# Context attention as one stream of steps: other places for the uses of a shared PSUM bank

### What is the reference?

```python
def _L1_xcond_ref(q, k, v, tau, delta, Wq, bq, Wk, bk, Wv, bv, Wo, bo):
    qh = (q @ Wq.T + bq).reshape(B, L, H, E)          # H = 16 heads of E = 16
    kh = (k @ Wk.T + bk).reshape(B, S, H, E)
    vh = (v @ Wv.T + bv).reshape(B, S, H, E)
    scores = jnp.einsum('blhe,bshe->bhls', qh, kh)
    scores = scores * tau[:, :, None, None] + delta[:, None, None, :]
    a = jax.nn.softmax(scale * scores, axis=-1)
    out = jnp.einsum('bhls,bshd->blhd', a, vh).reshape(B, L, D)
    return out @ Wo.T + bo
...
x = x + _L0_xcond_ref(_layernorm(x, axis=-1), ctx_1024, ctx_1024, ...)
x = x + _L0_ffn_ref(_layernorm(x, axis=-1), ...)
x = x + _L1_xcond_ref(_layernorm(x, axis=-1), ctx_1024, ctx_1024, ...)
```

### Which lines change?

No instruction is added or removed. The slots of the steps are changed, and with them the order in which each engine does them. Most projections, transposes and output products go to other units. In all jobs but the first, the first key half is projected 17 units ahead of the job instead of 56, behind the second query half, which moves from 9 to 23 units ahead. The two value projections move from 25 and 6 units ahead of the job to 8 and 15 units into it. The normalization's steps on VectorE are spaced differently.

```diff
         if l > 0:
-            for n, slot in enumerate((-122, -120)):
-                order.put(at + slot + 0.5, "stat1", j, n)
+            for n in range(2):
+                order.put(at - 130 + 4 * n + 0.5, "stat1", j, n)
             for n in range(8):
-                order.put(at - 118 + 2.5 * n + 0.5, "root1", j, n)
-            order.put(at - 98, "lift", j)
-            order.put(at - 97, "gain", j)
+                order.put(at - 122 + 2 * n + 0.5, "root1", j, n)
+            order.put(at - 104, "lift", j)
+            order.put(at - 103, "gain", j)
         if b == 0:
-            order.put(at - 60, "fold", j)
-        for n, slot in enumerate((-84, -82)):
-            order.put(at + slot + 0.5, "stat", j, n)
+            order.put(at - (117.1 if j else 60), "fold", j)
+        for n in range(2):
+            order.put(at - 84 + 3 * n + 0.5, "stat", j, n)
         for n in range(4):
-            order.put(at - 80 + 3 * n + 0.5, "root", j, n)
-        order.put(at - 66, "apply", j)
-        order.put(at - 64, "bias", j)
-        for c, (k_at, n_at, q_at, v_at) in enumerate(((-56, -43, -33, -25), (-12, -40, -9, -6))):
+            order.put(at - 78 + 2 * n + 0.5, "root", j, n)
+        order.put(at - 70, "apply", j)
+        order.put(at - 69, "bias", j)
+        k_slots = ((-58, -57), (-55, -54)) if j == 0 else ((-17.1, -16.1), (-6.3, -5.3))
+        for c, (k_at, n_at, q_at, v_at) in enumerate(zip(k_slots, (-43, -39.5), ((-32.5, -31.5), (-23.5, -22.5)),
+                                                         (8.5, 15.9))):
             order.put(at + n_at, "turn_n", j, c)
-            for kind, slot in (("k", k_at), ("q", q_at)):
+            for kind, slots in (("k", k_at), ("q", q_at)):
                 for i in range(DC):
-                    order.put(at + slot + i, kind + "mul", j, DC * c + i)
-                order.put(at + slot + 1.2, kind + "out", j, c)
-                order.put(at + slot + 1.3, kind + "split", j, c)
-                order.put(at + slot + 1.4, kind + "rows", j, c)
+                    order.put(at + slots[i], kind + "mul", j, DC * c + i)
+                for n, name in enumerate(("out", "split", "rows")):
+                    order.put(at + slots[-1] + 0.2 + 0.1 * n, kind + name, j, c)
             order.put(at + v_at, "v", j, c)
...
-            order.put(at + HG * NT * (g + 1) + 2.1, "turn", j, g)
-            order.put(at + LAG + 7 + 16 * g + 13.3, "select", j, g)
+            order.put(at + HG * NT * (g + 1) + 2.9, "turn", j, g)
+            order.put(at + LAG + 21 + 16 * g, "select", j, g)
...
-        for c in range(DC):
-            order.put(at + LAG + 45 + 32 * c + 0.3, "back", j, c)
-            order.put(at + (106, 112)[c] + 0.3, "outp", j, c)
+        for c, (b_at, o_at) in enumerate(((69, 117), (101, 119.3))):
+            order.put(at + b_at, "back", j, c)
+            order.put(at + o_at, "outp", j, c)
```

### Where does the old version spend its time?

The page is one execution under the profiler, slowest core; times in us unless marked ns, Lnnn a source line. Parts: engine busy times, 40 slices in busy tenths (PEclk is TensorE's granted clock), DMA queues, the critical chain, the costliest instruction groups (busy, mean ns, idle before and its releaser), DMA issues. The chain is left out here.

```text
span 2531.6 us, 25699 instructions
## 1 busy us (share of the span) xinstructions
PE 1878.7 (74%) x8310; PEld 1099.7 (43%) x8310; DVE 1196.3 (47%) x3710; ACT 703.9 (28%) x1052; POOL 469.1 (19%) x587
## 2 busy tenths in 40 slices
PE   6888888889988669755966596619999943333994
PEld 3232333233345325523542354217888842222773
DVE  4668778866645455545555554630101135552011
ACT  2465555555610131123112211302222210000220
POOL 3322322231000120022003101233112011112302
PEclk8999999999989678867977797759999975555997
DMA  5542232223021401150105021306565521112442
GB/s 157 62 61 39 39 45 33 39 39 52 1 61 57 52 15 58 31 53 28 56 22 51 28 69 23 37 14 218 179 199 190 172 69 34 34 33 82 151 132 77
DMA packets 175092, 176.64 MB, mean 70 GB/s; under 512 B 24038, under 2 KB 163179, under 8 KB 174959
## 3 DMA queue, kind: packets, MB, share of 16 engines
q1 hardware_dynamic: 163087, 157.37, 27.6%
q0 software_dynamic: 9440, 15.28, 2.3%
q10 hardware_dynamic: 2432, 2.36, 0.3%
HBM read 120.68 MB, written 15.07 MB: 54 GB/s over the span
## 5 line engine op out<-in xcount | busy, mean ns | idle before, releaser
L1892 DVE TENSOR_REDUCE ctxat_mx<-banks 128x1 f32<-128x512 f32 x512 | 335.1, 687 | 143.5 <-PE banks L1640 141.1
L1810 ACT ACTIVATE ctxat_probs<-banks 128x1024 f32<-128x1024 f32 x256 | 260.8, 1024 | 176.8 <-PE banks L1661 155.5
L1094 PE MATMUL banks<-mx_w,mx_hidden 128*128 128x256 f32 (+1 forms) x1120 | 251.2, 382 | 4.0 <-ACT mx_hidden L1107 1.2
L1082 PE MATMUL banks<-mx_xt,mx_w 128*128 128x256 f32 (+1 forms) x992 | 239.4, 400 | 9.1 <-DMA mx_b<-in_m_b 9.1
L1107 ACT ACTIVATE mx_hidden<-banks,mx_b 128x256 f32<-128x256 f32 (+1 forms) x248 | 121.0, 488 | 442.7 <-PE banks L1082 442.7
L1640 PE MATMUL banks<-ctxat_ks,ctxat_qs 99*128 99x512 bf16 x512 | 192.3, 393 | 60.1 <-DVE ctxat_mx L1892 57.0
L1094 PEld LDWEIGHTS banks<-mx_w,mx_hidden 128*128 128x128 f32 (+1 forms) x1120 | 202.8, 184 | 46.1 <-ACT mx_hidden L1107 10.1
L121 PE MATMUL banks<-ident,n 128*128 128x128 f32 x160 | 39.4, 428 | 237.9 <-DVE n L112 237.9
L1082 PEld LDWEIGHTS banks<-mx_xt,mx_w 128*128 128x128 f32 x992 | 191.4, 194 | 52.3 <-issue 14.4
L1661 PE MATMUL banks<-ctxat_qs,ctxat_ks 101*128 101x512 bf16 x512 | 156.0, 386 | 0.9 <-ACT ctxat_probs L1810 0.7
L1640 PEld LDWEIGHTS banks<-ctxat_ks,ctxat_qs 99*128 99x128 bf16 x512 | 49.7, 97 | 246.0 <-DVE ctxat_mx L1892 186.7
(11 more groups left out here) (424 smaller groups left out, 2866.4 us busy)
## 6 DMA issues: line engine op xcount, KB each, us to landing
mx_w<-in_m_w SPq DMA_DIRECT2D x62, 1024.0 KB, 7.0
ctxat_ks<-ctxat_kp SPq DMA_DIRECT2D x96, 128.0 KB
ctxat_qs<-ctxat_qp SPq DMA_DIRECT2D x96, 128.0 KB, 5.7
results<-mx_res SPq DMA_DIRECT2D x62, 128.0 KB, 1.7
cmix_wg<-in_gate_w SPq DMA_DIRECT2D x60, 128.0 KB, 2.2
cmix_wu<-in_up_w SPq DMA_DIRECT2D x60, 128.0 KB, 2.4
cmix_wd<-in_down_w SPq DMA_DIRECT2D x60, 128.0 KB, 2.4
at_ks<-at_kp SPq DMA_DIRECT2D x48, 128.0 KB, 5.4
```

The source lines that it names most:

```text
L1082: ins = nc.tensor.matmul(m.ps[:, 2 + n % 4, 0:rows], k["w1"][:, i % 2, c, f * P:(f + 1) * P], k["xt"][:, i % 2, c, :], start=(c == 0), sto ...
L1094: ins = nc.tensor.matmul(m.ps[0:tiles[t], 6 + u % 2, 0:D], k["hidden"][:, i % 2, f, starts[t]:starts[t] + tiles[t]], k["w2"][:, i % 2, f, ...
L1810: nc.scalar.activation(k["probs"][:, u % 4, :, :], m.ps[:, at:at + 2, :], ACT.Exp)\
L1892: v.tensor_reduce(k["mx"][:, g % 2, n // HG % NT, n % HG:n % HG + 1], m.ps[:, u % 2, :], AX_X, ALU.max)\
```

### How long did it take before?

| | before |
|---|---|
| time, median of 3 | 2526.7 us (2526.32 to 2527.8) |
| profiled execution | 2533.14 us, span 2531.6 us |
| TensorE matmul, whole span | 1878.7 us busy (74%) |
| VectorE / ScalarE / GpSimd | 1196.3 / 703.9 / 469.1 us busy |
| maxima on VectorE (L1892) | 512 times, 335.1 us, from 70.9 to 683.6 us |
| TensorE, 260 to 360 us | 87.38 of 100 us busy, granted clock 0.98 |
| VectorE, 260 to 360 us | 73.68 of 100 us busy |

### What did the forecast say?

The prediction took TensorE, in fixed order with short waits, as nearly the limit in context attention: 2526.7 - 30 + 38, about 2534 us, 8 in 10 between 2506 and 2556; slower by over 0.2% had 0.48.

### Faster or slower?

About level: a run takes 0.46% more time than it did.

The changed kernel took 2538.58 us (median of 5 runs, 2535.72 to 2540.05), the kernel before 2526.32 us (5 runs): ratio 1.0046, 95% interval 1.0031 to 1.0061, slower by 11.6 us. The change's own stage shows it whole: the first gating product of the layer behind the stream starts on VectorE at 746.19 us of the span, before at 734.17 us, 12.0 us later.

The account below looks back on a forecast made before the run.

Parts of the forecast that it names:

- Its main step: SyncE's in-order copies: second query half's wait for a buffer and hold back the first key half's; 28 us lost.
- The stall's size: Start of seven batches: 14 us of copies against 10 us of work, so 4 us of stall each, 28 us.
- The late start: First batch: query copies behind the second key half's split and 3.8 us of copies, about 6 us later.
- The 4 us for value projections that no longer hide in the start: First batch: value projections no longer hidden in its start, 4 us, counted in the 38 us loss.
- The gain: TensorE's short waits in context attention shrink: 18 us at the bank, 12 us on VectorE, about 30 us together.
- the waits for the shared bank: Value projection (9.4 us) and transposed maxima (9.0 us) wait for the bank; spreading its uses removes most, 18 us together.
- the waits on VectorE: TensorE's 54.4 us of waits on VectorE's maxima shrink less, as normalization and division steps remain between; 12 us gained.
- loss of 38 us: Seven batches' stalls on key copies, 28 us, plus the first batch's later start, about 6 us and 4 us.
- The range's faster side: Copies land in 4.4 us, stall 1 us per batch, smoother order saves 40 us: about 2504 us; over 0.2% faster 0.37.

### Why was the prediction right in its sum, and where its terms were off?

**The main cause: copies in order that hold back the next batch's keys.** The prediction forecast a small loss, 2534 us (range 2506 to 2556), and 2538.6 us were measured. Its main step was that SyncE, which issues copies strictly in order, would now stand in front of the second query half's copies until the previous batch's sixteenth score pair freed their buffer, with the first key half's copies waiting behind them though their own buffer was free (put first, they left at 282.43 us, ahead of that release at 286.99). That is what the trace shows: in seven batches TensorE waited 25.8 us in all for key rows, a wait that the kernel before did not have. With nothing changed but SyncE's order, the key copies ahead of the query copies, this wait was gone and the kernel 21.5 us faster (ratio to the kernel before 0.9961, where the changed kernel had 1.0046), which is more than the whole slowdown of 11.6 us. The same edit on top of the old start of the first batch gave 21.0 us (1.0023 to 0.994).

**The stall's size.** It was put at 4 us in each of seven batches, 28 us: copies for 8.4 us, 5.7 us until the last has landed, and ten units of work that last 10 us. In the batch at 300 us the copies took 8.7 us and TensorE went on 6.6 us later, while the work lasted some 12.5 us, so that 2.84 us of waiting were left; on average it was 3.7 us. The waits were priced well, what follows them was not: behind each wait TensorE ran part of the next 7 us at 1.2 GHz (granted clock 0.51 to 0.76), and some maximum matmuls took 0.61 us in place of 0.39. The Trainium skill says in "TensorE: Matmul & The Clock Gate", What's actually happening, that the default state is throttled and that activity releases it; the trace agrees for the batch at 300 us, 1.00 in the 7 us up to the wait's end and 0.52 in the 7 us behind it.

The 21.5 us are not the full price, since 14 us of other waits came back when the copies were put in order (told below). A larger figure comes out of a pair of runs that both have the first job's old order: with the key copies held back 1.0023, with the key copies first and the bias addition out of VectorE's way 0.9871. The difference is 38.4 us, of which 25.7 us were the waits themselves; seven slow stretches of 6.4 to 7 us behind them add up to 17 us more at most, an estimate from their clocks. The bias addition's place differs in this pair too. That it has no part in the difference is argued from VectorE's scalings of the maxima (9.4 and 10.0 us in the two runs, so no long meetings in either); no run moved the bias addition in the changed kernel alone.

**The late start.** The first batch's query copies were to come 6 us later behind the second key half's split and copies. With that half put back between the query halves alone, the first maximum came 6.1 us earlier and the kernel was 5.8 us faster, uncertain by 5 us; the stage's end came 3.4 us earlier, so that a part was caught up. With the key copies in order as well, the same edit brought the first maximum and the stage's end 9 us forward. The 4 us for value projections that no longer hide in the start were not measured by themselves.

**The gain: right in sum, wrong in its parts.** The prediction gave 18 us to the waits for the shared bank and 12 us to the waits on VectorE. That the parts add up to about 30 us was luck: one was put too high by some 14 us, the other too low by 17. The bank's waits of the value projection and the transposed maxima, 9.4 and 9.0 us, did fall away. But 14.5 us of others arose at the new places: 8.8 us (before 0.9) where the output's transpose waits for ScalarE's copy, 6.6 us where the key projection waits for the division on VectorE. The waits on VectorE fell by 29 us, from 54.4 to 25.3. The step that failed is "the waits on VectorE shrink less, as the normalization and division steps between the maxima remain". The kernel before had two groups of longer waits on the maxima, and both are gone from the changed kernel, whose longest is 1.0 us. Sixteen waits of 1.0 to 1.3 us, 18.3 us together, are the larger group; the three looked at (273.85, 280.54 and 320.68 us) stand behind the very steps of division and normalization that the prediction kept. That their new spacing removed these waits is read from the traces and was not tested alone. Five waits of 1.96 us, 9.8 us together, have nothing to do with these steps, but with VectorE and GpSimd no longer meeting.

**The cause that was not seen: VectorE held up by GpSimd.** In the kernel before, nine scalings of the maxima took 2.1 to 2.3 us in place of 0.17 us, five of them at a job's start while GpSimd added the output bias. With that addition moved alone the kernel before became 16.4 us faster (0.9935): five waits of 1.96 us went, and the clock behind them, 0.74 to 0.75 before, was 1.00. In the changed kernel the meetings at the job starts do not happen, for an odd reason: GpSimd waits 121 us in all for the key rows to land before it may split the next key half, and its bias addition comes late as well. The new order's fault hid an old one. So when the key copies were put first, the addition met VectorE's work on the maxima again at five job starts (four times the scaling, once the subtraction behind it), and 14 us of waits on the maxima came back; with both losses undone the kernel was 15.2 us below the one before, and with the bias addition moved as well 32.6 us.

The page of the Trainium skill "SBUF — State Buffer", Who interferes with whom, has a rule for this: VectorE in a two-port mode, which an operation of the scaling's kind (tensor_scalar) can enter where its operands allow it, and GpSimd share a pair of ports, and whoever issues first keeps it for the whole instruction. The trace with the key copies first agrees: GpSimd began at 300.19 us and ran 2.34 us, VectorE's scaling began at 300.38 and ended at 302.57.

**The account.** The runs add up the 11.6 us in two ways. With the bias addition left where the change puts it: the new places, without the held-back copies and the late start, -15.2 us; the key copies held back, +21.0 us; the late start, +5.8 us. With the bias addition put out of the way first: -16.4 us for that; the new places, -16.2 us (0.9935 to 0.9871); the key copies held back, +38.4 us; the late start, +5.8 us. Both close by construction, and what they show is the size of each step; the second rests on the argument on the bias addition's place. Against the prediction's gain of 30 us and loss of 38 us stand 15.2 and 26.8 us in the first, 32.6 and 44.2 us in the second. In the changed kernel as it stands the meetings are absent, which is the second's view. In either, gain and loss are off to the same side, so that their difference comes out closer than they do: the direction was earned by the held-back copies, the closeness of 2534 to 2538.6 us in part by luck.

The range's faster side named a stall of 1 us per batch and a gain of 40 us. Neither came: the shortest of the seven waits was 2.84 us.

### What carries over to other kernels?

When the order of steps changes, follow each engine's list by itself, the copy queue above all: a step that waits for a buffer holds back every later step on that engine, also those whose own data and buffer are ready. Price a new wait of TensorE with the slower clock behind it, not only by its length. And look for small VectorE operations that take ten times their usual time: if GpSimd works at that moment, moving the GpSimd operation can be worth as much as the schedule around it (here 16.4 us against 15.2 to 16.2).

### What did the runs show of the hardware that was not expected?

- A VectorE scaling of 128x16 elements, 0.17 us by itself, took 2.19 us while a GpSimd addition of 128x1024 float32 ran (2.34 us), and ended as that ended. A subtraction of 128x16 elements with two inputs took 2.26 us in the same place.
- A wait of TensorE of 1.96 us in an otherwise busy stream was followed, five times of five, by 6.5 to 6.7 us at a granted clock of 0.74 or 0.75. Behind one of 2.84 us it was 0.52, with matmuls of 0.61 us for 512 columns in place of 0.39. For seven waits, 25.7 us long together, the price in time was 21.0 us where other waits came back in their place, and 38.4 us in the pair of runs where none did, if the bias addition's place has no part in it.
- Moving one GpSimd addition took 16.4 us off the kernel before, while TensorE's waits on the maxima fell by 8.9 us only; the rest goes with the clock, which was 0.74 to 0.75 behind the five waits that went and 1.00 at those places without them. This is read from the traces and was not tested apart from the waits.
